# State-space stage: the last columns of the states that GpSimd weighs are carried by ScalarE, with the front steps at other units

## What was changed

The copy of the last columns by GpSimd (L737) is taken out. ScalarE copies them instead, one unit at a time, at the unit four later, where it already waits for that scan; GpSimd still waits, before it weighs in place, until the columns are carried. At the same time nearly every front step is placed at another unit. (`is_apart(u)` tells the units that GpSimd weighs, `ND` is 4, `RW` 12.)

```diff
-    OUT_AT = (59, 59)
-    REST_AT = 7
-    ADD_AT = (8, 13)
-    STATS_AT = (8, 9, 12, 13)
-    AGGREGATE_AT = (13,)
-    DEVIATION_AT = (16,)
-    SHIFTS_AT = (14,)
-    NORMALIZE_AT = (16, 16, 16, 16)
-    TURN_AT = (17, 18)
+    OUT_AT = (58, 61)
+    REST_AT = 6
+    ADD_AT = (7, 12)
+    STATS_AT = (7, 7, 12, 12)
+    AGGREGATE_AT = (12,)
+    DEVIATION_AT = (15,)
+    SHIFTS_AT = (13,)
+    NORMALIZE_AT = (15, 15, 15, 17)
+    TURN_AT = (16, 18)
     ROWS_AT = (18, 18)
-    UP_AT = (19, 22, 22, 23)
-    COPY_U_AT = (21, 24, 25, 27)
-    HEAD_AT = (45,)
-    CV_AT = (26, 26, 32, 33)
-    GATE_U_AT = (32, 38)
-    XP_AT = (37,)
-    ROWS_OF_X_AT = (42,)
-    DECAYS_AT = (45,)
-    DTP_AT = (41, 41, 41, 43)
+    UP_AT = (20, 21, 21, 21)
+    COPY_U_AT = (21, 23, 23, 29)
+    HEAD_AT = (42,)
+    CV_AT = (24, 26, 27, 32)
+    GATE_U_AT = (32, 39)
+    XP_AT = (35,)
+    ROWS_OF_X_AT = (41,)
+    DECAYS_AT = (55,)
+    DTP_AT = (36, 39, 41, 48)
     STEP_AT = (44, 48)
-    DTU_AT = (49, 49, 56, 65)
-    ZP_AT = (49, 51, 51, 51)
-    COPY_Z_AT = (50, 56, 59, 59)
+    DTU_AT = (51, 51, 58, 69)
+    ZP_AT = (50, 52, 52, 56)
+    COPY_Z_AT = (50, 54, 56, 58)
     GATE_Z_AT = (59,)
-    TAPS_AT = (16, 21, 21, 23)
-    SKIPS_AT = (64,)
+    TAPS_AT = (21, 21, 21, 21)
+    SKIPS_AT = (60,)
@@ weigh_apart, GpSimd
             if g % 2 == 0:
-                eng.tensor_copy(carry[:, u % UNITS:u % UNITS + 2], rows[:, :, BANK - 1]).then_inc(carried_apart, 2)
                 eng.wait_ge(carried_apart, apart_carried(u + 2))
             eng.tensor_tensor(rows, rows,
                               bc_units[:, g % 2, 1, q:q + 1, :].to_broadcast([P, 2, BANK]), ALU.mult).then_inc(weighted_apart, 2)
@@ scalar, ScalarE
                 before, p0 = divmod(u - ND, UNITS)
+                if before % 2 == 0 and is_apart(u - ND):
+                    eng.activation(carry[:, p0:p0 + 1], hc[:, (u - ND) % RW, BANK - 1:BANK], ACT.Copy).then_inc(carried_apart, 1)
                 if before % 2 == 0 and not is_apart(u - ND):
```

## The computation

```python
def _selective_scan(u, dt, A, Bm, Cm, Dp):
    dA = jnp.exp(dt[..., None] * A)
    dBu = (dt * u)[..., None] * Bm[:, :, None, :]

    def step(h, inp):
        dA_t, dBu_t, C_t = inp
        h = dA_t * h + dBu_t
        y = jnp.einsum('ben,bn->be', h, C_t)
        return (h, y)
    ...
    return y + u * Dp

def _mamba(x, in_w, cw, cb, xw, dtw, dtb, A_log, Dp, ow):
    ...                                   # xz = x @ in_w, convolution, silu, projections to dt, B, C
    y = _selective_scan(u, dt, A, Bm, Cm, Dp)
    y = y * jax.nn.silu(z)
    return y @ ow
```

## The kernel as it stood

| | |
|---|---|
| time, median of 3 runs | 1834.68 us (1834.13 to 1835.63) |
| profiled execution | 1840.61 us, span of its slowest core 1838.9 us |
| PE, busy | 1458.0 us (79%) |
| DVE (VectorE), busy | 1319.4 us (72%) |
| POOL (GpSimd), busy | 1121.4 us (61%) |
| ACT (ScalarE), busy | 898.8 us (49%) |
| state-space stage | about the first 930 us: GpSimd's last weighing of the stage starts at 919.9 us |

### Its profile

One profiled execution on the slowest core, in us unless ns is written; L12 is line 12 of the kernel. 1 busy time (PEld: TensorE's weight loads), 2 busy tenths in 40 slices (PEclk: granted clock), 3 DMA queues, 4 the chain that ended last, 5 costly groups with the idle time before them and its releaser, 6 DMA issues. The chain is left out here.

```text
span 1838.9 us, 19335 instructions; the slowest of 8 cores (1815.9 to 1838.9 us)
## 1 busy us (share of the span) xinstructions
PE 1458.0 (79%) x6088; PEld 782.2 (43%) x6088; DVE 1319.4 (72%) x1952; ACT 898.8 (49%) x1584; POOL 1121.4 (61%) x692
## 2 busy tenths in 40 slices
PE   5586877758777796973479868998799999789978
PEld 2122222223221332320055533333688888536767
DVE  2898999999999999989946557663744444364752
ACT  4785776848678576764443443555211111213430
POOL 1899999999999999999951231111465664200110
PEclk9688887879787676875569966889799999899999
DMA  4746463663746645463310055200211120275000
GB/s 111 185 105 157 92 162 82 161 139 60 177 95 136 135 102 129 105 166 75 87 24 1 1 130 93 36 1 1 92 63 42 35 69 1 65 152 150 28 1 6
DMA packets 91015, 158.53 MB, mean 86 GB/s; under 512 B 24943, under 2 KB 49442, under 8 KB 90530
## 3 DMA queue, kind: packets, MB, share of 16 engines
q1 hardware_dynamic: 89954, 156.51, 36.5%
q10 hardware_dynamic: 960, 0.79, 0.2%
HBM read 133.25 MB, written 23.72 MB: 85 GB/s over the span
## 5 line engine op out<-in xcount | busy, mean ns | idle before, releaser
L763 POOL TENSOR_TENSOR arena<-rounded 128x1024 f32<-128x1024 f32 x256 | 597.6, 2360 | 12.7 <-DMA rounded<-mb_dt_rows 11.4
L923 ACT ACTIVATE psum<-rounded,arena 128x512 f32<-128x512 f32 x512 | 339.1, 684 | 144.5 <-DVE arena L999 129.6
L1036 DVE TENSOR_TENSOR_SCAN psum<-psum,arena 128x512 f32<-128x512 f32 x320 | 391.3, 1243 | 24.5 <-POOL arena L763 10.2
L1134 PE MATMUL psum<-arena 128*32 128x512 f32 x1024 | 188.8, 825 | 169.2 <-POOL arena L739 149.1
L1036 DVE TENSOR_TENSOR_SCAN arena<-psum,arena 128x512 f32<-128x512 f32 x192 | 238.5, 1243 | 37.8 <-POOL arena L763 22.2
L739 POOL TENSOR_TENSOR arena<-arena,rounded 128x1024 f32<-128x1024 f32 x96 | 226.1, 2356 | 12.6 <-DVE arena L1036 5.2
L342 POOL TENSOR_TENSOR rounded<-arena,rounded 128x512 fp32r<-128x512 f32 (+2 forms) x89 | 152.7, 1722 | 121.9 <-DVE rounded L337 119.9
L999 DVE TENSOR_TENSOR arena<-psum,rounded 128x512 f32<-128x512 f32 x320 | 214.3, 670 | 0.0
L389 PE MATMUL psum<-rounded 128*128 128x512 f32 (+2 forms) x552 | 197.4, 358 | 8.2 <-POOL rounded L342 3.2
L390 PE MATMUL psum<-rounded 128*128 128x512 f32 (+2 forms) x552 | 189.6, 344 | 0.0
L391 PE MATMUL psum<-rounded 128*128 128x512 f32 (+2 forms) x552 | 189.3, 343 | 0.0
(11 more groups left out here) (352 smaller groups left out, 2339.4 us busy)
## 6 DMA issues: line engine op xcount, KB each, us to landing
rounded<-mb_dt_rows SPq DMA_DIRECT2D x124, 512.0 KB, 9.0
arena<-L_ffn_w SPq DMA_DIRECT2D x34, 512.0 KB, 5.8
mb_dt_rows<-arena SPq DMA_DIRECT2D x32, 512.0 KB, 8.0
rounded<-mb_bc_rows SPq DMA_DIRECT2D x28, 512.0 KB, 11.2
arena<-f_parts SPq DMA_DIRECT2D x36, 128.0 KB, 6.9
arena<-L_attn_in_proj_w SPq DMA_DIRECT2D x4, 1024.0 KB, 13.8
arena<-l_k_parts SPq DMA_DIRECT2D x24, 128.0 KB, 5.3
arena<-L_attn_out_proj_w SPq DMA_DIRECT2D x4, 512.0 KB, 11.6
```

The lines of the kernel that those rows point to most:

```text
L763: eng.tensor_tensor(drive[:, v % RD], dt_units[:, i % 2, j:j + 2, 1, :], bc_units[:, g % 2, 0, q:q + 1, :].to_broadcast([P, 2, BANK]), ALU ...
L923: eng.activation(state(u), dt_units[:, i % 2, j, 0, :], ACT.Exp, scale=a_neg[:, g // BLOCK % 2, p:p + 1]).then_inc(decay_ready, 1)
L1036: eng.tensor_tensor_scan(hidden(u), state(u), drive[:, u // 2 % RD, u % 2, :], first, ALU.mult, ALU.add).then_inc(scanned, 1)
L1134: mm = eng.matmul(ps[32 * k:32 * k + 32, Y + m % 2, :], sums, hc[:, (u - j + k) % RW, :], start=False, stop=q == NP - 1)
```

## Measured

Slower: a run takes 0.58% more time than it did.

| | before | after |
|---|---|---|
| time | 1834.4 us (median of 4) | 1846.5 and 1843.0 us |
| ratio to before | | 1.0058, 95% interval 1.0033 to 1.0084 |
| span of the profiled run's slowest core | 1838.9 us | 1844.8 us |
| start of GpSimd's last weighing, mean of the eight cores | 920.9 us | 932.2 us |

Two further runs of the changed kernel (1945 and 1948 us) had one die at a lower clock and are left out. The forecast was 1824 us (1813 to 1836), faster.

The account below looks back on a forecast made before the run. GpSimd was taken to bound the state-space stage, with VectorE next. Taking 48 copies of about 0.33 us off it frees 16 us, of which two thirds, about 11 us, come through: 1824 us, range 1813 to 1836.

Parts of the forecast that it names:

- That GpSimd is the limit of the stage: State-space stage: GpSimd busy 107.55 of 109 us in an even segment, VectorE 103.71, so GpSimd limits.
- That the copies are worth 16 us of GpSimd's time: Four even segments: 48 copies leave GpSimd's queue, about 0.33 us each, 16 us in all.
- That ScalarE's copies are off the path: ScalarE's 96 one-column copies, about 0.165 us each, 16 us, fit in its idle time of over 140 us.
- strongest way to the other side: Even segments: GpSimd stalls behind ScalarE's gates and step sizes, 20 stalls cancel the 16 us, about 1840 us; slower 0.12.
- That a third is lost because VectorE is the next limit: Even segments: VectorE, some 4 us per segment behind GpSimd, lets through two thirds of 16 us, about 11 us.
- That the moved front steps are worth nothing by themselves: Front steps placed at other units: taken as worth nothing by themselves.

## Looking back

### Why the prediction was wrong

In what follows the stage is the state-space stage, about the first 930 us, and its end is the start of GpSimd's last weighing, mean of the eight cores of the profiled run: 920.9 us before, 932.2 us after. GpSimd makes the drives (inputs of VectorE's scans) and weighs some of the scanned states (multiplies them by C, in place); before it weighs a pair in one of the four even segments, the pair's last columns must have been copied for the next segment. Those copies, which the change gave to ScalarE, are the carry. The front steps, which the change moved, are the next segment's norm, projections, convolution and gates, which every engine does between its units; an odd segment follows each even one.

**The main cause.** The changed kernel is slower because VectorE's shift instruction, which multiplies two small tensors in SBUF (the means and reciprocal deviations of a norm, 128 x 4 numbers), stands still while GpSimd works back to back: its eight executions took 32.7 us together on the slowest core instead of 10.2 (30.8 to 34.6 instead of 7.5 to 14.8 over all cores). VectorE's scans come late by it, and so does ScalarE, and GpSimd then waits for both. With the shift rewritten to four one-column instructions of one tensor input, and nothing else altered, the changed kernel's stage ended 19.6 us earlier (912.6 instead of 932.2 us), and its time fell from 1.0058 of the kernel before to 0.9980 (0.9947 to 1.0013), no longer clear of it. The same edit to the kernel before took only 6.0 us from its stage. That the shift is what differs is therefore shown; the difference of 13.6 us is more than the 11.3 us that the stage lost.

Cores of one and the same run agree with this. In the kernel with the moved front steps alone, two cores had one shift of 7.8 us and took 857.9 and 858.6 us from GpSimd's first weighing to its last; the six without took 852.4 to 852.9 us, and with the one-input shift all eight took 852.3 to 852.9 us.

**What it stands for.** Every shift that took over 0.3 us, on all cores of the four kernels that have the two-input form, ended 16 to 25 ns after the end of a GpSimd instruction. The 7.85 us one that started at 411.44 us ended at 419.29, GpSimd's last instruction of that stretch at 419.27. A form with one tensor input took 0.19 to 0.21 us each wherever it fell, and so did not stand at all; the aggregate of the means a little ahead of the shift, as small, with one tensor input and not rewritten, took 0.15 to 0.18 us. The Trainium skill, page "SBUF — State Buffer", section "Who interferes with whom", says that a VectorE instruction with two SBUF inputs contends with a GpSimd instruction that reads SBUF, and one with at most one SBUF input, outside the two-port modes, does not. These traces agree, with up to 7.86 us against 0.2. They show as well that a blocked instruction may be passed over at several of GpSimd's instruction boundaries: the one at 411.44 at three (412.32, 414.62 and 416.91 us), until GpSimd ran out of work.

**That GpSimd is the limit of the stage: right.** Where GpSimd's wait for the carry was left out (in the changed kernel with the one-input shift), the stage's end followed it, from 912.6 to 900.3 us.

**That the copies are worth 16 us of GpSimd's time: nearly right in size, but not had.** That kernel without the wait ended its stage 13.1 us earlier than the one that keeps GpSimd's copies and is otherwise the same (900.3 against 913.4 us). Those are the copies.

**That ScalarE's copies are off the path: wrong.** This is the first step that failed. ScalarE's idle time, over 140 us, was taken as room, but the weighing needs one certain instruction of an ordered queue. GpSimd waited 18.0 us for the copies in 13 stops, and 14.2 us in 14 stops (0.4 to 2.4 us each) once the shift was cured, each on the slowest core. Of these 14.2 us, 12.1 came in nine stops behind a pair of ScalarE's table loads: at a gate, for one, a table load of 1.28 us, two silus of together 1.26 us and another load of 1.28 us stand ahead of a copy whose scan had ended 4.4 us earlier. With the wait left out the stage ended 12.3 us earlier. So, without the shift, the carry gained 13.1 us and gave back 12.3: it is worth 0.8 us, or 1.2 counted from GpSimd's first drive, as good as nothing.

The prediction had this as its strongest way to the other side: 20 stops of 1 us or more behind ScalarE's gates and step sizes, and about 1840 us. In kind it came, with 13 stops, but alone it takes the gain away and does not make the kernel slower (1827.2 us with the shift cured). That its 1840 us lies near the measured 1843.0 and 1846.5 us is luck; the shift, which makes up the difference, was in no part of the prediction.

**That a third is lost because VectorE is the next limit: not so.** In the kernel without the wait GpSimd waited for VectorE 0.8 us in all, and 13.1 of the 16 us came through. What was lost in the changed kernel was lost to ScalarE's queue and to the shift.

**That the moved front steps are worth nothing by themselves: wrong.** This is the second step that failed, and the one that turned a gain into a loss; it was put at nothing without a reason. Alone, with GpSimd's copies kept, the moved steps made the kernel faster, 0.9960 of the time (0.9947 to 0.9974) and 6.8 us of stage. With the one-input shift in both kernels they are worth only 1.5 us of stage (913.4 against 914.9); the other 5.3 us are the shift, which in the odd segments took 2.3 to 4.8 us in 21 of 24 executions before and 0.93 to 0.96 us in 22 of 24 with the steps moved. And combined with the carry the same places gave shifts of 7.83 to 7.86 us in all 24. The parts do not add: the moved steps alone end the stage 6.8 us earlier, the carry alone 3.2 us later, both 11.3 us later.

**What the forecast could have seen.** The kernel before has it in its own trace: eight shifts of one shape, from 0.16 to 4.59 us on the slowest core. The waiting shows as busy time of VectorE, so VectorE's list of waits does not have it; ScalarE's has its shadow, 13.4 us of waiting for the shift. One of the long ones (start us, duration us; L763 is a drive, L739 a weighing, L984 the shift):

```profile
404.42 2.36 POOL L763 TENSOR_TENSOR arena<-rounded 128x1024 f32<-128x1024 f32 x1
406.72 2.35 POOL L739 TENSOR_TENSOR arena<-arena,rounded 128x1024 f32<-128x1024 f32 x1
...
406.80 4.59 DVE L984 SCALAR_TENSOR_TENSOR arena<-arena 128x4 f32<-128x4 f32 x1
...
412.67 2.36 POOL L763 TENSOR_TENSOR arena<-rounded 128x1024 f32<-128x1024 f32 x1 [1.30 <-DVE psum L1036]
```

**What stays open.** At which of GpSimd's boundaries a standing shift gets in: with the moved steps alone it did at the first (0.95 us), in the changed kernel not at three, though it came 1.4 us into a drive in both. So why the carry made nearly all shifts of the odd segments longer (with the steps moved from 0.95 to 7.85 us, with the steps unmoved to 4.6 to 5.1 us on every core) is only that the engines meet otherwise; it was not isolated. Nor was the part of the loss with the carry alone that lies behind the stage.

### What to carry to other kernels

When an engine is the limit because it never pauses, look at every instruction of its neighbour that reads two tensors from SBUF: here 128 x 4 numbers cost up to 7.86 us, and a form with one tensor input 0.2 us an instruction. Work moved to an engine that is idle on average is free only if the one instruction that is waited for comes early in that engine's queue; here 13 us of saving met 12 us of waiting. A minimum and a maximum beside the mean of an instruction's duration (here 0.16 and 7.85 us) show what the engine's own wait list did not, since this wait was booked as busy time.

### What the runs showed of the hardware

A VectorE instruction of 128 x 4 numbers and two tensors from SBUF lasted 0.16 us with GpSimd idle and up to 7.86 us with GpSimd at work, over three ends of GpSimd instructions without getting in; in the kernel with the moved front steps alone the same instruction got in at the first, after 0.95 us. In every case over 0.3 us it ended 16 to 25 ns after the end of a GpSimd instruction. Four instructions of one column with one tensor input and a scalar from SBUF took 0.55 us together at the same place, with GpSimd at work throughout, and a statistics instruction with one tensor from SBUF 0.15 to 0.18 us. VectorE's scans, which read the decays from PSUM and the drive from SBUF, took 1.24 us in the mean, and 1.29 at most, in every kernel beside the same GpSimd work.
